# Experts two at a time, and a gather with a bound, in a routed-experts and attention kernel

## Chip, cores and metric

The kernel runs on one core of a Trainium2 chip. The metric is the device time of one execution in microseconds (us), median of several runs. The engines are PE (TensorE), DVE (VectorE), ACT (ScalarE), POOL (GpSimd) and SP (SyncE, which issues most DMAs); each works through its own list of instructions in order, and they wait for each other on semaphores.

## The reference

x has 8 x 256 = 2048 tokens of 256 numbers. A layer norm gives xn. An attention (with a layer norm of its own) and a feed-forward network both read xn, and the result is x + attention * silu(ffn). The part that this document is about is the routed half of the feed-forward network: 64 experts, hidden width 176, six experts a token.

```python
x = hidden_states.reshape(-1, orig_shape[-1])
router_logits = x @ gate_w.T
probs = jax.nn.softmax(router_logits, axis=-1)
topk_w, topk_idx = jax.lax.top_k(probs, K)
topk_w = topk_w / jnp.sum(topk_w, axis=-1, keepdims=True)
combine = jnp.sum(jax.nn.one_hot(topk_idx, E, dtype=x.dtype) * topk_w[..., None], axis=1)
h = jax.nn.silu(jnp.einsum('th,eih->tei', x, experts_w1))
y = jnp.einsum('tei,ehi->teh', h, experts_w2)
routed_out = jnp.einsum('teh,te->th', y, combine)
```

All arrays are fp32.

## The kernel before

Four stages follow each other. First the layer norm, the router and the lists: for each expert a list of 256 slots (`slot_token`), each slot with the number of a token, 0 where no token fills it. 2048 tokens with six experts each fill 12288 of the 64 x 256 = 16384 slots. Should an expert have more than 256 tokens, a second round would follow (`again`); with these inputs there is none. Second comes the experts' stage, third the gather of each token's six y rows, fourth, interleaved with the third, attention and the shared network.

In the experts' stage an expert is worked on as follows. POOL copies its column of the slot list to `idx_sb` (line 438) and gathers the x rows of the slots, 128 at a time, two indirect DMAs an expert, into `xg` (line 443). PE transposes them, four 128x128 blocks (line 1165), into a PSUM bank; ACT copies that to `xg_t` (line 574). PE multiplies with w1 ("up"): 128 of the 176 hidden rows in two matmuls of 256 columns (line 1176), the remaining 48 ("rest") in four matmuls of 128 columns, the first half of the slots to output partitions 0 to 47, the second half to 64 to 111 (line 1179), so that rest stands in 128 columns of the same bank. ACT takes the tanh of 384 columns (line 577), DVE makes silu of it (twice it, in `hid`, line 788). PE multiplies with w2 ("down"): for each half of the slots one matmul over 128 hidden rows (line 1189) and one over the rest (line 1190), again over 128 rows, where `w2r_sb` holds the 48 rows of w2 at the partitions of that half and zeros elsewhere. DVE copies y out of PSUM (line 795), SP stores both experts of a pair with one DMA, and loads the weights of a pair ahead.

PE's order is written by hand in `steps`: up of one expert, transposes of the next, down of the one before it, so that two experts are in flight and each wait lies behind the other expert's work. Loads, gathers and stores are double-buffered by pairs (`c` is the pair's buffer, `i` the expert in it). All loops of this stage are hardware loops with one body written out ahead. DVE also runs `finish` here (lines 805 to 828), which works out the weights and y rows of one tile of tokens for every four experts, in two parts, and in the first half of the stage the statistics for the attention's layer norm (line 870). After the last store POOL begins to gather y rows (line 502).

In the profile's rows most of these tiles share one name, `space_a`, since they lie in one piece of memory; `w_sb` is w1 or w2, `bank` is PSUM.

## Time and profile before

| what | value |
|---|---|
| runs | 471.38, 468.0, 471.12 us, median 471.12 |
| profiled execution, span | 468.2 us |
| PE busy | 400.5 us, 86% of the span |
| DVE / ACT / POOL busy | 282.0 / 155.5 / 263.2 us |
| experts' stage | from about 78 to 316 us |

The profile is of one execution. Busy time of an engine is the time in which at least one of its instructions runs; PE's matmuls are pipelined, so that the distance from start to start tells what one costs, not its duration. In a row an entry such as [1.23 <-PE bank L1190] is the engine's idle time before it and what ended it; `issue` stands for a wait that the profile can't put down to anything.

### The profile page before, as it was taken

How to read it: one execution, taken by the hardware profiler on the slowest of the kernel's cores; microseconds unless marked ns; L12 is line 12 of the kernel's file. 1: busy time of each engine (PE TensorE's matmuls, PEld its weight loads, DVE VectorE, ACT ScalarE, POOL GpSimd, SP SyncE). 2: the span in 40 equal slices, each digit the busy share in tenths (PEclk: the TensorE clock that was granted, in tenths of full speed). 3: DMA queues.
4: the chain of work that ended last, by engine and by line, in shares of the span. 5: the costliest groups of instructions: out<-in, count | busy, mean ns of one | idle time of the engine just before them, and what ended most of it. 6: DMA issues, size and time to landing. Idle time of an engine off the chain costs nothing.

```text
span 468.2 us, 8583 instructions
## 1 busy us (share of the span) xinstructions
PE 400.5 (86%) x2385; PEld 324.8 (69%) x2385; DVE 282.0 (60%) x934; ACT 155.5 (33%) x308; POOL 263.2 (56%) x353
## 2 busy tenths in 40 slices
PE   0986679999999999999999999995999998899020
PEld 0975567777777777777877777774888877687010
DVE  6599961465555656475554545453189677668436
ACT  2658722222233222222332222234344433422000
POOL 4523326666555555555555555502777777777772
PEclk9997998999999999999999999999899999989655
DMA  8560003688878787787878787742333433433341
GB/s 274 206 196 12 2 24 94 214 251 259 261 235 267 237 264 236 245 263 232 264 233 276 225 262 246 212 132 70 110 95 92 124 112 89 123 109 101 107 121 59
DMA packets 59894, 81.13 MB, mean 173 GB/s; under 512 B 6656, under 2 KB 52448, under 8 KB 59872
## 3 DMA queue, kind: packets, MB, share of 16 engines
q1 hardware_dynamic: 48416, 50.38, 34.5%
q0 software_dynamic: 10752, 29.37, 21.4%
q10 hardware_dynamic: 704, 1.12, 0.7%
q8 instruction: 10, 0.16, 0.1%
q14 instruction: 12, 0.10, 0.1%
HBM read 59.87 MB, written 20.97 MB: 173 GB/s over the span
## 4 chain that ended last, share of the span: by engine, by line
PE 61%; POOL 13%; issue 11%; DVE 8%; DMA 4%; ACT 1%; POOLq 0%; DVEq 0%; ACTq 0%
PE bank L1176 12%; PE bank L1189 12%; PE bank L1190 12%; POOL space_a L502 12%; PE bank L1165 8%; PE bank L1179 8%; DMA space_a<-y_rows,yi_sb 2%; PE bank L1271 2%; DVE space_b L963 2%; PE bank L1112 2%; PE bank L1091 1%; DVE space_b L741 1%; DVE space_a L743 1%; PE bank L1122 1%; PE bank L1280 1%
## 5 line engine op out<-in xcount | busy, mean ns | idle before, releaser
L443 POOL DMA_INDIRECT space_a<-xn_rows,idx_sb x128 | 122.9, 960 | 97.2 <-PE bank L1165 61.0
L502 POOL DMA_INDIRECT space_a<-y_rows,yi_sb x96 | 101.1, 1054 | 33.9 <-issue 26.8
L577 ACT ACTIVATE space_a<-bank 128x384 f32<-128x384 f32 x64 | 31.4, 490 | 165.8 <-PE bank L1179 165.8
L795 DVE COPY space_a<-bank 128x512 f32<-128x512 f32 x64 | 44.2, 690 | 60.6 <-PE bank L1190 59.9
L1189 PE MATMUL bank<-w_sb,space_a 128*128 128x256 f32 x256 | 76.5, 381 | 0.0
L1190 PE MATMUL bank<-w2r_sb,space_a 128*128 128x256 f32 x256 | 76.2, 379 | 0.0
L1176 PE MATMUL bank<-space_a,w_sb 128*128 128x256 f32 x256 | 66.2, 381 | 0.7 <-issue 0.7
L788 DVE SCALAR_TENSOR_TENSOR space_a<-space_a,bank 128x384 f32<-128x384 f32 x64 | 35.3, 551 | 45.8 <-ACT space_a L577 43.2
L1176 PEld LDWEIGHTS bank<-space_a,w_sb 128*128 128x128 f32 x256 | 48.7, 191 | 7.4 <-issue 0.9
L1190 PEld LDWEIGHTS bank<-w2r_sb,space_a 128*128 128x128 f32 x256 | 48.7, 190 | 6.5
L963 DVE SCALAR_TENSOR_TENSOR space_b<-space_a,wk_sb,space_b 128x256 f32<-128x256 f32 x92 | 38.6, 478 | 15.9 <-DMA space_a<-y_rows,yi_sb 15.8
L1189 PEld LDWEIGHTS bank<-w_sb,space_a 128*128 128x128 f32 x256 | 43.8, 191 | 3.5 <-issue 0.2
L1112 PE MATMUL bank<-xn_t,up_sb 128*128 128x256 f32 (+3 forms) x192 | 44.7, 383 | 0.0
L1165 PE MATMUL bank<-ident,space_a 128*128 128x128 f32 x256 | 42.5, 289 | 1.2 <-DMA space_a<-xn_rows,idx_sb 1.2
L1179 PE MATMUL bank<-space_a,w_sb 128*48 128x128 f32 x512 | 41.7, 284 | 0.0
L574 ACT COPY space_a<-bank 128x512 f32<-128x512 f32 x64 | 37.5, 586 | 8.6 <-PE bank L1165 4.5
L1179 PEld LDWEIGHTS bank<-space_a,w_sb 128*48 128x48 f32 x512 | 25.2, 123 | 21.5 <-issue 21.5
L1112 PEld LDWEIGHTS bank<-xn_t,up_sb 128*128 128x128 f32 (+1 forms) x192 | 34.0, 181 | 6.5 <-DVE hs L700 0.2
L1165 PEld LDWEIGHTS bank<-ident,space_a 128*128 128x128 f32 x256 | 27.1, 141 | 13.5 <-issue 11.9
L1122 PE MATMUL bank<-down_sb,hs 128*128 128x256 f32 (+1 forms) x96 | 24.5, 409 | 4.8 <-DVE hs L700 4.7
L1122 PEld LDWEIGHTS bank<-down_sb,hs 128*128 128x128 f32 (+1 forms) x96 | 19.3, 206 | 9.2 <-DVE hs L700 6.4
L824 DVE SCALAR_TENSOR_TENSOR f_hit<-f_key,f_top,f_round_w 128x64 f32<-128x64 f32 x96 | 21.0, 280 | 0.0
(146 smaller groups left out, 494.1 us busy)
## 6 DMA issues: line engine op xcount, KB each, us to landing
y_rows<-space_a SPq DMA_DIRECT2D x32, 512.0 KB, 4.2
w_sb<-in_w_t SPq DMA_DIRECT2D x32, 352.0 KB, 4.8
w_sb<-in_w_main SPq DMA_DIRECT2D x32, 256.0 KB, 2.9
w2r_sb<-in_w_rest SPq DMA_DIRECT2D x64, 96.0 KB, 3.2
x_all<-in_x_rows SPq DMA_DIRECT2D x4, 512.0 KB, 9.1
xn_rows<-xn_all SPq DMA_DIRECT2D x4, 512.0 KB, 3.1
space_a<-xn_rows,idx_sb POOLq DMA_INDIRECT x128, 3.9
out_rows<-space_b SPq DMA_DIRECT2D x8, 256.0 KB, 2.2
```

Source lines behind the costliest of these rows:

```text
L443: pool.indirect_dma_start(xg[c][i][:, h, :], None, xn_rows, bass.IndirectOffsetOnAxis(ap=idx_sb[c][i][:, h:h + 1], axis=0)).then_inc(xg_in ...
L502: pool.indirect_dma_start(yg[i][:, s, k, :], None, y_rows, bass.IndirectOffsetOnAxis(ap=yi_sb[i][:, s, k:k + 1], axis=0)).then_inc(yg_in[i ...
L574: act.copy(xg_t[i][:].rearrange("p c s -> p (c s)"), bank[i][:]).then_inc(xg_t_ready[i], 1)
L795: dve.tensor_copy(y_sb[c][:, i, :, :].rearrange("p s d -> p (s d)"), bank[4 + i][:]).then_inc(y_ready[i], 1)
L963: dve.scalar_tensor_tensor(out=ffn[:, s, :], in0=yg[i][:, s, k, :], scalar=wk_sb[:, s, k:k + 1], in1=extra[:, 2 * b + s, :] if in_extra(b) ...
L1112: ins = pe.matmul(dst[0:SW[m], part * S:(part + 1) * S], up_sb[:, k, part * SI + m * P:part * SI + m * P + SW[m]], xn_t[:, k, bass.ds(b * ...
L1122: ins = pe.matmul(dst[:, s * H:(s + 1) * H], hs[0:SW[m], m, s * P:(s + 1) * P], down_sb[0:SW[m], m, :], start=m == 0, stop=m == SC - 1)
L1165: ins = pe.transpose(bank[i][:, k * SLOTS + h * P:k * SLOTS + (h + 1) * P], xg[c][i][:, h, k * P:(k + 1) * P], ident[:])
L1176: pe.matmul(bank[2 + i][:, 0:SLOTS], w1_sb[c][:, i, k, 0:P], xg_t[i][:, k, :], start=k == 0, stop=k == HC - 1)
L1179: ins = pe.matmul(bank[2 + i][64 * h:64 * h + IR, SLOTS:SLOTS + P], w1_sb[c][:, i, k, P:I], xg_t[i][:, k, h * P:(h + 1) * P], start=k == 0 ...
L1189: pe.matmul(bank[4 + i][:, h * H:(h + 1) * H], hid[i][:, h * P:(h + 1) * P], w2_sb[c][:, i, :], start=True, stop=False)
L1190: ins = pe.matmul(bank[4 + i][:, h * H:(h + 1) * H], hid[i][:, SLOTS:SLOTS + P], w2r_sb[c][:, i, h, :], start=False, stop=True)
```

## The change

Three things are changed together. (1) PE works on the two experts of a pair together: up of both, transposes of both experts of the next pair, down of both. The rest of both experts stands in one bank: expert 0 in partitions 0 to 47, expert 1 in 64 to 111, each over 256 columns; tanh and silu are done over 256 columns for expert 0 and over 512 for expert 1 (its own 256 and the rest of both). The rest of the down product goes over the 48 rows of each expert alone, without the padding with zeros, and the narrow w2 is loaded once. Half of the copy of y moves from DVE to ACT, and one semaphore tells that a pair's y is done. (2) A slot without a token holds 2048, one past the last row, and the gather has a bound and leaves such slots out; slots alternate between the two gathers of an expert, and the y store writes two rows, 2 KB, at a time. (3) In the first round all loops of the stage are written out, and POOL gathers with the slot list itself as index, without a copy.

```diff
+            def up(c, n, m):
+                pe.wait_ge(w1_in[c], 16 * (m + 1))
+                for i in range(2):
+                    pe.wait_ge(xg_t_ready[i], n + 1)
+                    pe.wait_ge(hid_ready[i], n)
+                    for k in range(HC):
+                        ins = pe.matmul(bank[2 + i][:, 0:SLOTS], w1_sb[c][:, i, k, 0:P], xg_t[i][:, k, :], start=k == 0, stop=k == HC - 1)
+                    if i == 0:
+                        ins.then_inc(up_done[0], 1)
+                for k in range(HC):
+                    for i in range(2):
+                        ins = pe.matmul(bank[3][64 * i:64 * i + IR, SLOTS:2 * SLOTS], w1_sb[c][:, i, k, P:I],
+                                        xg_t[i][:, k, :], start=k == 0, stop=k == HC - 1, skip_group_check=True)
+                ins.then_inc(up_done[1], 1)
...
+            def down(c, n, m):
+                pe.wait_ge(w2_in[c], 48 * (m + 1))
+                for i in range(2):
+                    pe.wait_ge(hid_ready[i], n + 1)
+                    pe.wait_ge(y_ready[i], n)
+                    for h in range(2):
+                        pe.matmul(bank[4 + i][:, h * H:(h + 1) * H], hid[i][:, h * P:(h + 1) * P], w2_sb[c][:, i, :],
+                                  start=h == 0, stop=False, skip_group_check=True)
                 for h in range(2):
+                    for i in range(2):
+                        ins = pe.matmul(bank[4 + i][:, h * H:(h + 1) * H], hid[1][64 * i:64 * i + IR, SLOTS + h * P:SLOTS + (h + 1) * P],
+                                        w2r_sb[c][64 * i:64 * i + IR, :], start=False, stop=True, skip_group_check=True)
+                ins.then_inc(y_done, 1)
...
+                def pair(n, c, m, m_next, last=False):
+                    up(c, n, m)
                     if not last:
+                        transpose_x(1 - c, n + 1, m_next)
+                    down(c, n, m)
```

The other engines (`four` and `hidden` on DVE, `pair` on ACT, `gather_x` on POOL, `load_w2` and `store_y` on SP):

```diff
                     for u in range(2):
+                        n = n0 + 2 * t + u
+                        hidden(0, n)
                         if u:
                             finish(r, t, 0)
-                        hidden(1, n0 + 2 * t + u)
-                        y_evac(u, 0, n0 + 2 * t + u, m0 + t)
...
+                        hidden(1, n)
+                        if u:
+                            finish(r, t, 1)
+                        y_evac(u, n, m0 + t)
...
+                def pair(n, c, m, m_next, last=False):
+                    for i in range(2):
+                        tanh(i, n)
+                    if not last:
+                        for i in range(2):
+                            x_evac(1 - c, i, n + 1, m_next)
+                    y_evac(c, n, m)
...
+                    rows = [slot_token[:, h, e:e + 1] for h in range(2)]
...
                     pool.indirect_dma_start(xg[c][i][:, h, :], None, xn_rows,
-                                            bass.IndirectOffsetOnAxis(ap=idx_sb[c][i][:, h:h + 1], axis=0)).then_inc(xg_in[c][i], 16)
+                                            bass.IndirectOffsetOnAxis(ap=rows[h], axis=0),
+                                            bounds_check=T - 1, oob_is_err=False).then_inc(xg_in[c][i], 16)
...
+                for i in range(2):
+                    sp.dma_start(w2r_sb[c][64 * i:64 * i + IR, :],
+                                 w2_rest[bass.ds(2 * p + i, 1), :, :].rearrange("o p d -> p (o d)")).then_inc(w2_in[c], 16)
...
-                rows = y_rows[bass.ds(2 * p * SLOTS, 2 * SLOTS), :].rearrange("(o t p) d -> p o t d", o=2, p=P)
+                rows = y_rows[bass.ds(2 * p * SLOTS, 2 * SLOTS), :].rearrange("(o p t) d -> p o (t d)", o=2, p=P)
```

PE in the experts' stage before, one step of an expert and the first rows of the next; a row's end is the output shape and the count of equal matmuls:

```order
L1176 MATMUL bank<-space_a,w_sb 128x256 x2
L1179 MATMUL bank<-space_a,w_sb 48x128 x4
L1165 MATMUL bank<-ident,space_a 128x128 x4
L1189 MATMUL bank<-w_sb,space_a 128x256
L1190 MATMUL bank<-w2r_sb,space_a 128x256
L1189 MATMUL bank<-w_sb,space_a 128x256
L1190 MATMUL bank<-w2r_sb,space_a 128x256
L1176 MATMUL bank<-space_a,w_sb 128x256 x2
L1179 MATMUL bank<-space_a,w_sb 48x128 x4
```

PE at the same place after the change, one pair:

```order
L1205 MATMUL bank<-space_a,w_sb 128x256 x4
L1210 MATMUL bank<-space_a,w_sb 48x256 x4
L1193 MATMUL bank<-ident,space_a 128x128 x8
L1222 MATMUL bank<-w_sb,space_a 128x256 x4
L1226 MATMUL bank<-w2r_sb,space_a 128x256 x4
```

For two experts PE issues four rest matmuls of 256 columns (L1210) instead of eight of 128 (L1179), and the rest of the down product (L1226) stands together behind the main part instead of alternating with it.

ACT in the stage before, the copies of the transposes (L574) and the tanh (L577), with an instruction of the loop between:

```order
L574 COPY space_a<-bank 128x512
L577 ACTIVATE space_a<-bank 128x384
L574 COPY space_a<-bank 128x512
L575 REGISTER_ALU
L577 ACTIVATE space_a<-bank 128x384
```

ACT after, the tanh of both experts (L589), the copies of the next pair's transposes (L584) and the copy of y (L594):

```order
L594 COPY space_a<-bank 128x512
L589 ACTIVATE space_a<-bank 128x256
L589 ACTIVATE space_a<-bank 128x512
L584 COPY space_a<-bank 128x512 x2
L594 COPY space_a<-bank 128x512
```

The two tanhs stand together, and one copy of y a pair is new on ACT.

POOL at the beginning of the stage before, with what each instruction waits for:

```order
L438 COPY idx_sb<-slot_token 128x2 [waits xn_stored,slots_ready,xg_in00]
L443 DMA space_a<-xn_rows,idx_sb 128x256 [waits idx_ready00,xg_t_done00]
L443 DMA space_a<-xn_rows,idx_sb 128x256
L438 COPY idx_sb<-slot_token 128x2 [waits xg_in01]
L443 DMA space_a<-xn_rows,idx_sb 128x256 [waits idx_ready01,xg_t_done01]
L443 DMA space_a<-xn_rows,idx_sb 128x256
```

POOL there after:

```order
L450 DMA space_a<-xn_rows,slot_token 128x256 [waits xn_stored,slots_ready]
L450 DMA space_a<-xn_rows,slot_token 128x256 x7
L450 DMA space_a<-xn_rows,slot_token 128x256 [waits xg_in00,xg_t_done00]
L450 DMA space_a<-xn_rows,slot_token 128x256
L450 DMA space_a<-xn_rows,slot_token 128x256 [waits xg_in01,xg_t_done01]
```

The index copies are gone, and the first eight gathers follow each other without a wait.

## Rows read from the trace of the kernel before

**Rows 1.** Table by stretches: us, busy PE, PEld, DVE, ACT, POOL, clock, DMA share, GB/s.
```profile
160.00:220.00 60.00, 60.00 (x385) 47.67 (x384) 34.79 (x146) 17.21 (x32) 33.68 (x49) 1.00 0.80 249
```

**Rows 2.** Timeline of PE, one expert: start, us, engine, line, operation, count.
```profile
180.34 0.64 PE L1179 MATMUL bank<-space_a,w_sb 128*48 128x128 f32 x8
180.91 0.66 PE L1165 MATMUL bank<-ident,space_a 128*128 128x128 f32 x4
181.40 0.60 PE L1189 MATMUL bank<-w_sb,space_a 128*128 128x256 f32 x2
181.84 0.59 PE L1190 MATMUL bank<-w2r_sb,space_a 128*128 128x256 f32 x2
...
183.13 1.03 PE L1176 MATMUL bank<-space_a,w_sb 128*128 128x256 f32 x4
184.09 0.65 PE L1179 MATMUL bank<-space_a,w_sb 128*48 128x128 f32 x8
```

**Rows 3.** Line 1179 from 180 to 186 us: duration in ns, least/median/most.
```profile
L1179 PE MATMUL bank<-space_a,w_sb x16: 272/273/310, 180.3 to 184.5; 128*48 128x128 f32 x16
```

**Rows 4.** Groups by line and form: busy us, mean ns, idle before and releaser.
```profile
L574 ACT COPY space_a<-bank 128x512 f32<-128x512 f32 x64 | 37.5, 586 | 8.6 <-PE bank L1165 4.5
L577 ACT ACTIVATE space_a<-bank 128x384 f32<-128x384 f32 x64 | 31.4, 490 | 165.8 <-PE bank L1179 165.8
...
L696 DVE SCALAR_TENSOR_TENSOR hg<-tg,bank 128x256 f32<-128x256 f32 x16 | 6.7, 417 | 6.3 <-ACT tg L528 6.3
L528 ACT ACTIVATE tg<-bank 128x256 f32<-128x256 f32 x16 | 6.0, 372 | 8.5 <-PE bank L1112 8.5
L989 DVE SCALAR_TENSOR_TENSOR space_b<-space_b 128x512 f32<-128x512 f32 x8 | 5.5, 692 | 0.9
```

**Rows 5.** Waits, whole span: us in total, times, longest.
```profile
POOL space_a L443 <- PE bank L1165: 61.0, 46, 1.3
```

**Rows 6.** Timeline of DVE in the experts' stage: first and last of each part of finish.
```profile
183.94 0.28 DVE L818 SCALAR_TENSOR_TENSOR f_round_w<-f_q,round_q,f_w 128x64 f32<-128x64 int32 x1
...
186.04 0.26 DVE L828 TENSOR_SCALAR weight<-f_wk,f_inv 128x6 f32 x1
186.22 0.74 DVE L870 BATCH_NORM_STATS2 stats<-xn_all  x2
...
191.45 0.28 DVE L806 SCALAR_TENSOR_TENSOR f_w<-exp_all,chosen 128x64 f32 x1
...
192.48 0.22 DVE L815 TENSOR_TENSOR f_key<-f_k,expert_row 128x64 f32<-128x64 f32 x1
```

**Rows 7.** Timeline of POOL and PE at the beginning of the experts' stage.
```profile
64.38 0.19 POOL L438 COPY idx_sb<-slot_token 128x2 uint32<-128x2 uint32 x1 [13.86 <-issue]
65.67 1.22 POOL L443 DMA_INDIRECT space_a<-xn_rows,idx_sb  x1 [1.11 <-issue]
...
67.19 0.95 POOL L443 DMA_INDIRECT space_a<-xn_rows,idx_sb  x1 [0.30 <-issue]
...
69.15 0.97 POOL L443 DMA_INDIRECT space_a<-xn_rows,idx_sb  x1 [0.81 <-POOL idx_sb L438]
...
70.39 0.66 PE L1165 MATMUL bank<-ident,space_a 128*128 128x128 f32 x4 [1.22 <-DMA space_a<-xn_rows,idx_sb]
...
75.15 3.05 PE L1122 MATMUL bank<-down_sb,hs 128*128 128x256 f32 x12
...
78.04 1.03 PE L1176 MATMUL bank<-space_a,w_sb 128*128 128x256 f32 x4
```

**Rows 8.** Timeline at the end of the experts' stage, DVE and POOL.
```profile
316.04 0.69 DVE L795 COPY space_a<-bank 128x512 f32<-128x512 f32 x1 [1.04 <-PE bank L1190]
...
322.50 0.19 POOL L491 COPY yi_sb<-y_row 128x16 uint32<-128x16 uint32 x1 [21.28 <-SPq L365]
```

**Rows 9.** DMA issues of the page: count, KB each, median us to landing.
```profile
y_rows<-space_a SPq DMA_DIRECT2D x32, 512.0 KB, 4.2
...
w2r_sb<-in_w_rest SPq DMA_DIRECT2D x64, 96.0 KB, 3.2
```

More of the change, by code:

```diff
@@ L188, in gated_moe_attention @@
         xg = [[room(0, 2 * H).rearrange("p (s d) -> p s d", s=2) for _ in range(2)] for _ in range(2)]
[L189 to L190 removed]
+        hid = [room(0, (i + 1) * SLOTS) for i in range(2)]
+        th = [room(0, (i + 1) * SLOTS) for i in range(2)]
         xg_t = [room(0, HC * SLOTS).rearrange("p (c s) -> p c s", c=HC) for _ in range(2)]
@@ L278, in repeat @@
         def repeat(eng, r, count, body):
-            first = int(isinstance(r, int))
-            if first:
-                body(0)
-            with eng.Fori(first, count) as j:
-                body(j)
+            if isinstance(r, int):
+                for j in range(count):
+                    body(j)
+            else:
+                with eng.Fori(0, count) as j:
+                    body(j)
         def batches(body, eng):
@@ L337, in experts, with four @@
                 n0 = r * (E // 2)
-                with sp.Fori(0, E // 4 - 1) as j:
+                def four(j):
                     for c in range(2):
@@ L569, in _, with x_evac, tanh, y_evac @@
                 gate_tanh(1, (SC + m) % 2, m, bank[7 - m % 2])
[L571 removed]
+            def x_evac(c, i, n, m):
                 act.wait_ge(xg_t_done[c][i], m + 1)
[L573 removed]
+                act.wait_ge(up_done[1], n)
                 act.copy(xg_t[i][:].rearrange("p c s -> p (c s)"), bank[i][:]).then_inc(xg_t_ready[i], 1)
+            def tanh(i, n):
                 act.wait_ge(up_done[i], n + 1)
                 act.wait_ge(hid_ready[i], n)
[L577 to L585 removed]
+                act.activation(th[i][:], bank[2 + i][:, 0:(i + 1) * SLOTS], ACT.Tanh, scale=0.5).then_inc(th_ready[i], 1)
+            def y_evac(c, n, m):
+                act.wait_ge(y_done, n + 1)
+                act.wait_ge(y_stored[c], 16 * m)
+                act.copy(y_sb[c][:, 0, :, :].rearrange("p s d -> p (s d)"), bank[4][:]).then_inc(y_ready[0], 1)
+            def experts(r):
+                n0, m0 = r * (E // 2), r * (E // 4)
+                def pair(n, c, m, m_next, last=False):
[5 more added lines that the diff above has]
+                    y_evac(c, n, m)
+                def four(j):
+                    pair(n0 + 2 * j, 0, m0 + j, m0 + j)
+                    pair(n0 + 2 * j + 1, 1, m0 + j, m0 + j + 1)
+                for i in range(2):
+                    x_evac(0, i, n0, m0)
+                repeat(act, r, E // 4 - 1, four)
+                j = E // 4 - 1
+                pair(n0 + 2 * j, 0, m0 + j, m0 + j)
+                pair(n0 + 2 * j + 1, 1, m0 + j, None, last=True)
             def again(r):
@@ L665, in _ @@
             dve.memset(taken[:, :, K:8], PAD).then_inc(dve_const, 1)
-            for i in range(2):
-                dve.memset(w2r_sb[i][:], 0.0).then_inc(w2r_clear, 1)
-                dve.memset(bank[2 + i][:], 0.0).then_inc(dve_const, 1)
-            N_CONST = 4
+            dve.memset(bank[3][:], 0.0).then_inc(dve_const, 1)
+            N_CONST = 3
             ln = [0]
@@ L839, in place_slots @@
                 dve.wait_ge(own_step, n + 2)
-                with nc.allow_low_precision(reason="one number below 2048 among zeros"):
+                with nc.allow_low_precision(reason="one number of at most 2048 among zeros"):
                     dve.tensor_reduce(lists[:], own[:].rearrange("p (g e) -> p g e", e=EG), AX_X, ALU.add).then_inc(own_step, 1)
@@ L883, in experts @@
                     ins.then_inc(var2_ready, 1)
-                    with dve.Fori(NT // 2, NT - 1) as t:
+                    for t in range(NT // 2, NT):
                         four(t)
                 else:
-                    with dve.Fori(0, NT - 1) as t:
+                    with dve.Fori(0, NT) as t:
                         four(t)
-                four(NT - 1)
             def add_extra(r):
```

129 lines of the change are left out of this document (44 added, 85 removed).

## The prediction

> **What bounds the kernel now.** I first read the table by stretches [rows 1]. Between 160 and 220 us PE is busy all 60 us at the full granted clock (1.00, 2.4 GHz), while DVE is busy 34.8, ACT 17.2 and POOL 33.7 us. The DMA share is 0.80, high but not full. So the experts' stage, which runs from about 78 to 316 us, is PE's. The timeline of PE [rows 2] shows the same by its starts: one expert's group of rest matmuls (L1179) begins at 180.34 and the next expert's at 184.09. That is 3.75 us an expert, 7.50 us a pair, and 32 pairs make 240 us of the 468.2. No row between carries an idle time, so whatever shortens PE's own work shortens the stage, until another engine or a wait comes up.
>
> The same rows give a price for every kind of work, from start to start, in which the pipelined ends don't count. The eight instructions of L1179 take 0.57 us, the four transposes 0.49, the four groups of the down product 0.43 each (181.40, 181.84, ... 183.13), the four instructions of L1176 0.96. An fp32 matmul is two instructions, so one of 256 columns costs 0.43 us and one of 128 columns would cost 0.215. L1176's two matmuls are then 0.86 and 0.10 is left. L1179's four would be 0.86 one after another and take 0.57. Each of them lasts 273 ns by itself [rows 3]; the two column halves (output partitions from 0 and from 64) therefore run side by side, as two slots of 0.215, and 0.14 is left. I book the 0.10 ahead and the 0.14 as the cost of going into the narrow form and out of it; 0.06 of the transposes' 0.49 (four at 0.109 are 0.43) is of that kind too.
>
> **The change part by part, PE.** A pair now is two experts of 0.96 + 0.57 + 0.49 + 1.73 = 3.75, so 7.50. After the change:
> - Up, main: four matmuls of 256 columns as before, 1.72, and one step of 0.10 into the narrow form where there were two: 1.82.
> - Up, rest: four matmuls of 48 columns by 256, expert 0 to partitions 0 to 47 and expert 1 to 64 to 111 of bank 3. They are the same two column halves, so two slots of 0.43, and 0.14: 1.00. Before 1.14.
> - Transposes: eight together, 0.92. Before 0.98.
> - Down, main: four matmuls over 128 rows, 1.73. Unchanged.
> - Down, rest: before, four matmuls over 128 rows (hidden rows padded with zeros), 1.73. Now four over 48 rows each, expert 0 in rows 0 to 47, expert 1 in rows 64 to 111, into different banks. No row of before shows two row groups. Between both ends, wholly side by side (two slots, 0.86) and one after another (1.73), I take the first, since the nearest rows, the column halves of L1179, overlap wholly. With 0.10 + 0.14 for the form: 1.10.
>
> The sum is 1.82 + 1.00 + 0.92 + 1.73 + 1.10 = 6.57 us, 0.93 less a pair. Of this 0.63 hangs on the row groups running side by side. The Trainium skill's page "TensorE: Matmul & The Clock Gate", Part 3, gives 3.07 times for four row tiles, not 4 times. By that share two tiles would give 1.54 times, 1.12 us instead of 0.86, and as an estimate the pair would be 6.83. No run here has shown row tiles yet.
>
> **What the other engines must do in 6.57 us.** ACT: a tanh of 256 and of 512 columns, two copies of the transposes, and now half of the evacuation of y. A 256-column tanh is 0.37 and a 384-column one 0.49 [rows 4], so 0.61 for 512 (estimate); with three copies of 0.59 that is 2.75 us. DVE: 0.42 + 0.69 for the hidden product (256 and 512 columns) and 0.69 for its half of y [rows 4]; with both parts of `finish` and the statistics in every second pair, 1.25 + 2.36 + 0.74 [rows 6], some 6.2 us. POOL: a gather is 0.95 to 0.97 and the idle before one whose indices are there 0.30, so four are 5.0 us; the index copy and the wait behind it (0.19 and 0.81) go [rows 7]. It waits for PE's transposes now [rows 5], that is, it has room. DMA: the copies of the narrow w2 go from 2 x 96 to 96 KB a pair, the y store has packets of 2 KB for 1 KB, and 12288 of 16384 slots are filled (2048 tokens by 6 experts), so a quarter of the 512 KB of gathers falls away [rows 9]. At 249 GB/s a pair moves 1.87 MB now; 0.22 MB less in 6.57 us is 251 GB/s, the same load as now.
>
> **Waits that the new order makes.** The down product of expert 1 needs hidden 1, which needs the last rest matmul. From the start R of the rests: their last instruction ends at R + 1.07, tanh (0.61) ends at R + 1.73, the hidden product (0.69) at R + 2.45, and PE, after 0.90 of rests, 0.09 + 0.92 of transposes and 0.86 of expert 0's main product, wants it at R + 2.79, its weights one slot sooner at R + 2.57. There is 0.1 to 0.3 us to spare. `finish` part 0 (191.45 to 192.70, 1.25 us, [rows 6]) lies ahead of hidden 1 on DVE in every second pair: hidden 0 ends at about R + 0.1, so it is through by R + 1.4, before the tanh. Part 1 (183.94 to 186.30, 2.36 us) lies ahead of DVE's y copy: from R + 2.45 to R + 4.81, just when y is done (R + 4.8). What a late y copy delays is only the next pair's down product, some 3 us later. So nothing is booked for waits, with at most 0.3 us a pair (10 us) if these small margins are all gone.
>
> **Gather with a bound.** No row shows one. From below: nothing, or less than now, since there is less to move. From above: an extra pass over 128 indices is nearest to the 0.19 us copy of them [rows 7], 1.26 + 0.19 = 1.45 us from gather to gather. POOL would be the bound only from 6.57 / 4 = 1.64. I book nothing; the slack of the four is the cover.
>
> **Unrolled loops.** All engines' first round is written out. PE shows no idle at the present loop's turns [rows 2], so nothing is gained there; fetching more code has no row of before. I book nothing, since PE's straight-line stretch from 75.15 to 78.04 runs through [rows 7], and a cost would show as PE idle that nothing releases; it belongs to the margin of 0.3 us a pair above.
>
> **Start and end.** At the start the index copy and the wait behind it go, so the first gather begins some 1.1 us earlier than 65.67 [rows 7], at about 64.5. But both experts' x must now be transposed before pair 0: the fourth gather is issued by about 69.5 and lands 2.3 later (as 68.14 to 70.39 now), so transposes end at 72.4, the shared product (3.05 us, now at 75.15) at 75.5, and pair 0 starts at 75.5 to 76.5. From 76: 31 pairs at 6.57 and a last one without transposes (0.92 less) but with a wait of 0.7 for hidden 1 make 210, so the last down product ends at 286, against 316.0 now [rows 8]. Behind it the y copy stands behind `finish`, 0.4 later than now. The tail (copy, store, first gather of y at 322.5 and the POOL-paced last stage) moves as a block: 30.0 - 0.4, so 29.5 us less. The profiled execution's 468.2 becomes 438.7. The median of the runs shown is 471.1, 2.9 above it (one run has 468.0), so I forecast 442.
>
> **Rivals.**
> - Row groups overlap in part, or the margin of 0.1 to 0.3 us is lost: for it speaks that nothing shows the row form, and that the LDWEIGHTS of the rest now have 128 columns each, of which two must fit a slot; against it, that L1179 overlaps in full. Halfway, 0.43 us a pair, is 14 us: 456. The page's 3.07 of 4 is inside this: 0.26 by 32 is 8 us, 450 as an estimate. Chance 0.22.
> - Row groups don't overlap at all: a pair is 7.43 us, 32 by 0.07 is 2 us, and 469. Different banks speak against it. Chance 0.08.
> - Slower: the bound makes POOL the pace. At 1.88 us from gather to gather (7.50 / 4, 0.62 over today's 1.26) the gain is gone, and each 0.1 us more costs 128 by 0.1, 13 us; at 2.0, 256 us of stage for 240 and 487 in all. For it speaks only that the row is missing; against it, that today's gather handles 128 indices in 0.96, and that a check is less work than the address it guards. Chance 0.06.
>
> **Numbers.** The forecast has 0.62 and, by itself, 436 to 447 (start and end 1 us either way, DVE and ACT margins, and the 2.9 between runs). The remaining 0.02 is for what I don't see. The range takes in the partial overlap: 436 to 459. A measurement of this kernel can tell about 1% from no change: faster 0.85, within 1% 0.08, slower 0.07.
>
> **What would show it.** PE's timeline after: the two column-tiled and the two row-tiled groups of a pair at about 1.0 us each, start to start, and a pair every 6.6. If the second rest group takes 1.7 or more, row groups don't overlap. If a row of PE's main down product carries idle from DVE, the hidden-1 margin is gone. If gathers last over 1.3 us and PE waits for DMA into xg, the bound pays itself on POOL. The forecast is wrong if the stage still ends after 305 us.

## The result, and the profile after

The changed kernel takes 448.68 us (median of 4 runs, 448.03 to 450.47) against 470.2 before: a ratio of 0.956, 95% interval 0.951 to 0.961. It is faster, as forecast, by 21.5 us and not by 29; 448.7 lies in the range (436 to 459) and 1.7 above the likeliest case's own range (436 to 447). The profiled execution has a span of 448.6, where the working gave 438.7. These 9.9 us are what has to be explained.

In the experts' stage PE is busy all the time at the full granted clock, as in [rows 1]. The table by stretches of after (columns as there):

```profile
160.00:220.00 60.00, 60.00 (x359) 42.98 (x358) 30.61 (x139) 23.20 (x44) 35.82 (x36) 1.00 0.79 245
```

The timeline of PE, its weight loads (PEld), ACT and DVE over one pair of after (start, us, engine, line, operation, count; in brackets idle before it and what ended it):

```profile
180.42 1.07 PE L1210 MATMUL bank<-space_a,w_sb 128*48 128x256 f32 x8
181.43 1.09 PE L1193 MATMUL bank<-ident,space_a 128*128 128x128 f32 x8
181.54 0.60 ACT L589 ACTIVATE space_a<-bank 128x512 f32<-128x512 f32 x1 [1.49 <-PE bank L1210]
...
182.17 0.69 DVE L816 SCALAR_TENSOR_TENSOR space_a<-space_a,bank 128x512 f32<-128x512 f32 x1 [0.51 <-ACT space_a L589]
182.25 1.60 PEld L1222 LDWEIGHTS bank<-w_sb,space_a 128*128 128x128 f32 x8
182.35 1.89 PE L1222 MATMUL bank<-w_sb,space_a 128*128 128x256 f32 x8
...
184.18 0.73 PEld L1226 LDWEIGHTS bank<-w2r_sb,space_a 48*128 48x128 f32 x8 [0.33 <-issue]
184.18 1.14 PE L1226 MATMUL bank<-w2r_sb,space_a 48*128 48x256 f32 x8
185.24 1.99 PE L1205 MATMUL bank<-space_a,w_sb 128*128 128x256 f32 x8
187.16 1.07 PE L1210 MATMUL bank<-space_a,w_sb 128*48 128x256 f32 x8
...
191.98 2.00 PE L1205 MATMUL bank<-space_a,w_sb 128*128 128x256 f32 x8
```

From 185.24 to 191.98 a pair takes 6.74, against 7.50 in [rows 2] and 6.57 forecast. From start to start:

| part of a pair | before | forecast | after |
|---|---|---|---|
| up, main (L1205) | 1.92 | 1.82 | 1.92 |
| up, rest, two column halves (L1210) | 1.14 | 1.00 | 1.01 |
| transposes (L1193) | 0.98 | 0.92 | 0.92 |
| down, main (L1222) | 1.73 | 1.73 | 1.83 |
| down, rest, two row groups (L1226) | 1.73 | 1.10 | 1.06 |
| pair | 7.50 | 6.57 | 6.74 |

The row groups do lie side by side: eight instructions of two experts in 1.06, and their eight weight loads in 0.73. (The step into the row form, 0.10, was booked in the rest and shows in the main product ahead of it, as 1.83.) No row of PE here carries an idle time from ACT or DVE. A gather lasts 1005 ns (960 before), and the queue of the gathers moves less; from the page's groups and queues (count, busy us, mean ns, idle before; packets, MB, share):

```profile
L450 POOL DMA_INDIRECT space_a<-xn_rows,slot_token x128 | 128.7, 1005 | 96.6 <-issue 96.3
...
q0 software_dynamic: 10752, 25.20, 20.8%
```

Before, the queue moved 29.37 MB. The start of the stage in the timeline of after:

```profile
64.13 0.29 DVE L875 TENSOR_SCALAR slot_token<-bank 128x128 uint32<-128x128 f32 x1 [1.16 <-PE bank L1181]
...
65.87 1.27 POOL L450 DMA_INDIRECT space_a<-xn_rows,slot_token  x1 [15.68 <-issue]
...
72.84 1.12 PE L1193 MATMUL bank<-ident,space_a 128*128 128x128 f32 x4 [1.95 <-DMA space_a<-xn_rows,slot_token]
73.75 3.88 PE L1149 MATMUL bank<-down_sb,hs 128*128 128x256 f32 x12
77.47 1.89 PE L1205 MATMUL bank<-space_a,w_sb 128*128 128x256 f32 x8
```

The first pair begins at 77.47 (forecast 75.5 to 76.5, of which the sum took 76). And the end of the stage:

```profile
290.79 1.13 PE L1222 MATMUL bank<-w_sb,space_a 128*128 128x256 f32 x4 [0.36 <-DVE space_a L816]
...
291.85 1.14 PE L1226 MATMUL bank<-w2r_sb,space_a 48*128 48x256 f32 x8
...
298.16 1.09 PE L1289 MATMUL bank<-ident,space_a 128*128 128x128 f32 x4 [5.17 <-issue]
299.19 0.20 POOL L499 COPY yi_sb<-y_row 128x16 uint32<-128x16 uint32 x1 [19.66 <-SPq L367]
```

The last down product ends at 293.0 (forecast 286, before 316.0). Then PE stands idle for 5.17 us before the attention's first transposes (L1289), where the kernel before has this row:

```profile
317.66 0.63 PE L1262 MATMUL bank<-ident,space_a 128*128 128x128 f32 x4 [1.66 <-issue]
```

So the 9.9 us are: 1.5 at the start (77.47 for 76), 5.3 in 31 pairs (0.17 each), 0.2 in the last pair, and 2.9 behind it (155.6 from its end to the end of the span, where 152.7 were forecast).

### The profile page after: what moved, and what is told of

Its sections match the earlier page's. It is cut to its first block, busy times and chain, and to the rows that moved or that the text cites. A ratio compares the mean times of both kernels' runs of the same rounds, so it can differ in the third digit from the quotient of the medians.

```text
span 448.6 us, 7233 instructions
## 1 busy us (share of the span) xinstructions
PE 380.1 (85%) x2129; PEld 292.6 (65%) x2129; DVE 258.4 (58%) x899; ACT 170.7 (38%) x340; POOL 260.3 (58%) x289
## 3 DMA queue, kind: packets, MB, share of 16 engines
q0 software_dynamic: 10752, 25.20, 20.8%
## 4 chain that ended last, share of the span: by engine, by line
PE 63%; issue 12%; DVE 9%; POOL 9%; DMA 4%; ACT 1%; POOLq 0%; DVEq 0%; ACTq 0%
PE bank L1205 14%; PE bank L1222 12%; PE bank L1226 8%; POOL space_a L510 8%; PE bank L1193 7%; PE bank L1210 7%; PE bank L1139 4%; PE bank L1149 3%; DMA space_a<-y_rows,yi_sb 2%; PE bank L1298 2%; DVE space_b L990 2%; PE bank L1118 2%; PE bank L1307 2%; DVE space_b L769 1%; DVE space_a L771 1%
## 5 line engine op out<-in xcount | busy, mean ns | idle before, releaser
L450 POOL DMA_INDIRECT space_a<-xn_rows,slot_token x128 | 128.7, 1005 | 96.6 <-issue 96.3
L816 DVE SCALAR_TENSOR_TENSOR space_a<-space_a,bank 128x256 f32<-128x256 f32 x64 | 35.4, 554 | 53.5 <-ACT space_a L589 52.7
L1205 PE MATMUL bank<-space_a,w_sb 128*128 128x256 f32 x256 | 63.7, 392 | 0.0
L1222 PE MATMUL bank<-w_sb,space_a 128*128 128x256 f32 x256 | 60.9, 380 | 0.4 <-DVE space_a L816 0.4
L589 ACT ACTIVATE space_a<-bank 128x256 f32<-128x256 f32 x64 | 31.4, 490 | 66.1 <-PE bank L1210 47.7
L1205 PEld LDWEIGHTS bank<-space_a,w_sb 128*128 128x128 f32 x256 | 46.2, 190 | 15.2 <-issue 10.3
L1222 PEld LDWEIGHTS bank<-w_sb,space_a 128*128 128x128 f32 x256 | 46.1, 191 | 6.0 <-DVE space_a L816 0.8
L823 DVE COPY space_a<-bank 128x512 f32<-128x512 f32 x32 | 22.1, 691 | 47.3 <-PE bank L1226 47.3
L594 ACT COPY space_a<-bank 128x512 f32<-128x512 f32 x32 | 18.8, 587 | 70.2 <-PE bank L1226 70.2
L1193 PE MATMUL bank<-ident,space_a 128*128 128x128 f32 x256 | 35.7, 282 | 2.8 <-DMA space_a<-xn_rows,slot_token 2.8
L1193 PEld LDWEIGHTS bank<-ident,space_a 128*128 128x128 f32 x256 | 27.7, 142 | 15.8 <-issue 12.4
L1226 PE MATMUL bank<-w2r_sb,space_a 48*128 48x256 f32 x256 | 36.3, 402 | 0.0
L584 ACT COPY space_a<-bank 128x512 f32<-128x512 f32 x64 | 34.5, 588 | 3.6 <-PE bank L1193 3.6
L1210 PE MATMUL bank<-space_a,w_sb 128*48 128x256 f32 x256 | 34.3, 389 | 0.0
L1226 PEld LDWEIGHTS bank<-w2r_sb,space_a 48*128 48x128 f32 x256 | 22.1, 186 | 12.0 <-issue 10.6
L1210 PEld LDWEIGHTS bank<-space_a,w_sb 128*48 128x48 f32 x256 | 13.8, 122 | 16.1 <-issue 10.6
```

What stands on the lines that cost most here:

```text
L450: pool.indirect_dma_start(xg[c][i][:, h, :], None, xn_rows, bass.IndirectOffsetOnAxis(ap=rows[h], axis=0), bounds_check=T - 1, oob_is_err= ...
L584: act.copy(xg_t[i][:].rearrange("p c s -> p (c s)"), bank[i][:]).then_inc(xg_t_ready[i], 1)
L816: dve.scalar_tensor_tensor(out=hid[i][:], in0=th[i][:], scalar=1.0, in1=bank[2 + i][:, 0:(i + 1) * SLOTS], op0=ALU.add, op1=ALU.mult).then ...
L1193: ins = pe.transpose(bank[i][:, k * SLOTS + h * P:k * SLOTS + (h + 1) * P], xg[c][i][:, h, k * P:(k + 1) * P], ident[:])
L1205: ins = pe.matmul(bank[2 + i][:, 0:SLOTS], w1_sb[c][:, i, k, 0:P], xg_t[i][:, k, :], start=k == 0, stop=k == HC - 1)
L1210: ins = pe.matmul(bank[3][64 * i:64 * i + IR, SLOTS:2 * SLOTS], w1_sb[c][:, i, k, P:I], xg_t[i][:, k, :], start=k == 0, stop=k == HC - 1, ...
```

## The experiments

My theory from these rows: the 0.17 a pair is the price of entering and leaving the narrow forms on matmuls that have 128 columns of weights; the 5.17 is a wait for the last copies of y (`y_ready`) that the change puts ahead of the branch over the second round; the start is late because of the order there. The rivals: the bound on the gather costs time; the row groups, new here, bring less than they seem; POOL's gathers of y set the end.

**Waiting later for y (e1_wait_late).** The wait goes behind the branch and the first batch's products.

```diff
-                for i in range(2):
-                    pe.wait_ge(y_ready[i], n0 + E // 2)
+                if not isinstance(r, int):
+                    for i in range(2):
+                        pe.wait_ge(y_ready[i], n0 + E // 2)
...
             scores_of(0)
+            for i in range(2):
+                pe.wait_ge(y_ready[i], E // 2)
```

> The changed kernel with one edit: PE's wait for the last copies of y (y_ready) stands behind the branch over the second round and behind the first batch's products instead of ahead of the branch. Theory 1 (the new wait holds PE's sequencer, so that the branch over the code of the second round, and the fetch behind it, begin only when y is copied; the last stage goes by PE's first transposes of z): PE's idle time between the last down product and those transposes falls from 5.17 us to between 1.7 and 2.2, the transposes begin 3 us earlier, the clock doesn't fall in the stretch behind, and the time is 3 to 5 us less, about 445. Theory 2 (the last stage goes by POOL's gathers of y, which begin at 299.19 in the changed kernel): the idle time may fall, and the time stays at 448 to 449.

Measured: 447.34, ratio 0.953 (0.950 to 0.956). Its timeline at the end of the stage:

```profile
295.79 0.66 PE L1290 MATMUL bank<-ident,space_a 128*128 128x128 f32 x4 [1.76 <-ACT space_a L629]
```

The idle time falls from 5.17 to 1.76, near the 1.66 of before: it was the wait's place. Of the 3.4 us the median shows some 1.7 (0.953 against 0.9567 of the repeated kernel below), and the two intervals overlap. In the profiled execution the first pair began 1.0 later than in after (78.49), with the shared product ahead of it at half the full clock (0.50), and from the first transposes to the end of the span it took 151.2 us against 150.4. Both lie within what executions of one order differ by (see e6, and the section on why). So the idle time that goes is shown, and what it is worth in time isn't shown by this run alone.

**No branch (e5_no_again).** The branch over the second round, which these inputs don't need, and its code are left out; the wait stays.

```diff
-            with eng.If(n > SLOTS):
-                with eng.Fori(1, ROUNDS) as r:
-                    with eng.If(n > r * SLOTS):
-                        again(r)
```

> The changed kernel without the branch and the code of the second round (which these inputs don't need, so nothing of their result is left out; an expert with over 256 tokens would not be served). In the changed kernel PE idles 5.17 us behind the last down product; moving its wait for y behind the branch left 1.76. Theory 1 (the branch, taken only when y is copied, costs the fetch of far code, some 3.4 us behind the wait): the idle time is 2.0 us, the copy of y (0.9) and ACT's first z (1.1), with the wait where it is; the time is 1 to 2 us less, about 447. Rival (the idle time belongs to the wait itself and to ACT's z, which stands behind the copy of y): the idle time stays at about 5 us and the time at 448.7.

Measured: 446.06, ratio 0.951 (0.947 to 0.955). The same place in its timeline:

```profile
294.20 0.72 PE L1285 MATMUL bank<-ident,space_a 128*128 128x128 f32 x4 [1.88 <-ACT space_a L625]
```

1.88 with the wait in place: the 3.3 us are neither the wait alone nor the branch alone, but the branch that comes after the wait. Before, the waits ahead of the branch are for x and the hidden product only, so PE could go through it while the last y was being copied. The time has 0.951 against 0.957 of the repeated kernel, with intervals that overlap. (The Trainium skill's page "Runtime: NRT & Kernel Launch", section "Instruction fetch mechanics", says that a taken branch to code that isn't already fetched stalls until it is; the 3.3 us fit that. The DMA view of after has three packets of the instruction queues within PE's idle time, from 293 to 298, and e5 has none from 291 to 298; e1, with 1.76 of idle, has three from 293 to 296. Which engine's code they bring isn't shown.)

**Late gathers of y (e8_late_gather).** POOL clears some unused memory, 3 us, ahead of the first gather of y.

```diff
             pool.wait_ge(rounds_done, 1)
+            pool.memset(own[:], 0.0)
+            for w in w1_sb:
+                pool.memset(w[:], 0.0)
+            for w in w2_sb:
+                pool.memset(w[:], 0.0)
```

> The changed kernel with POOL clearing 3456 columns that nobody reads any more (some 3 us) ahead of its first gather of y, so that the last stage's gathers begin 3 us later and all else is as it was. Theory 1 (in the changed kernel the last stage's first batches go by PE's chain, which begins 1.0 us ahead of the gathers where it was 4.9 before the change): the time rises by at most 1 us, to 449.5. Theory 2 (the last stage is paced by the gathers from the first one on, as the prediction had it): 3 us more, 451.7.

Measured: 450.76, ratio 0.962 (0.958 to 0.966), against 0.957 of the changed kernel; the intervals overlap. Its timeline:

```profile
296.71 1.08 PE L1294 MATMUL bank<-ident,space_a 128*128 128x128 f32 x4 [5.04 <-issue]
...
300.80 0.20 POOL L504 COPY yi_sb<-y_row 128x16 uint32<-128x16 uint32 x1
```

The gathers begin 4.1 us behind PE's transposes instead of 1.0, and from these transposes to the end of the span it takes 152.1 (448.8 less 296.71) instead of 150.4. The other eleven executions took 149.1 to 151.2 there, the kernel before among them with 150.5, though its gathers begin 4.8 behind PE's transposes. By the ratios the time rose by 2.4 us, between the two theories. So what a later gather costs stays open.

**No bound (e2_no_bound).** Empty slots hold token 0 again, and the gather has no bound (of the edit, the gather).

```diff
-                                            bass.IndirectOffsetOnAxis(ap=rows[h], axis=0),
-                                            bounds_check=T - 1, oob_is_err=False).then_inc(xg_in[c][i], 16)
+                                            bass.IndirectOffsetOnAxis(ap=rows[h], axis=0)).then_inc(xg_in[c][i], 16)
```

> The changed kernel without its second part: an empty slot holds token 0 again, and the gather has no bound. Theory 1 (the gather is hidden behind PE): within 1 us of the changed kernel's 448.7; a gather is 0.96 us again instead of 1.005, software DMA moves 29.4 MB instead of 25.2, and PE's period of a pair stays 6.74. Theory 2 (the left-out rows free DMA time that PE's loads need): the period rises and the time is over 452. Theory 3 (the bound's 0.045 us a gather is on the path): 128 of them, 443.

Measured: 448.51, ratio 0.955 (0.953 to 0.958), the same as after. The gathers in its groups by line, and its table by stretches:

```profile
L450 POOL DMA_INDIRECT space_a<-xn_rows,slot_token x128 | 121.6, 950 | 101.9 <-issue 101.3 <-PE bank L1191 0.6
```
```profile
160.00:220.00 60.00, 60.00 (x357) 42.73 (x355) 31.52 (x146) 22.99 (x44) 34.14 (x36) 1.00 0.83 263
```

The bound costs POOL 55 ns a gather (1005 for 950) and saves the DMA engines a few per cent (0.79 for 0.83 of their time, 245 for 263 GB/s). Neither reaches the end: the bound and the empty slots bring nothing that can be measured. (That slots alternate and that y is stored 2 KB at a time stays as it is in e2.)

**Rest over 128 rows in the new order (e3_wide_rest).** w2's narrow part is padded with zeros again, so that the down product's rest runs over all rows (of the edit, the product).

```diff
-                        ins = pe.matmul(bank[4 + i][:, h * H:(h + 1) * H], hid[1][64 * i:64 * i + IR, SLOTS + h * P:SLOTS + (h + 1) * P],
-                                        w2r_sb[c][64 * i:64 * i + IR, :], start=False, stop=True, skip_group_check=True)
+                        ins = pe.matmul(bank[4 + i][:, h * H:(h + 1) * H], hid[1][:, SLOTS + h * P:SLOTS + (h + 1) * P],
+                                        w2r_sb[c][:, i, :], start=False, stop=True, skip_group_check=True)
```

> The changed kernel with the rest of the down product over all 128 rows again: the narrow w2 is kept padded with zeros for each expert (cleared at the start, as before the change), the order of work is that of the change. Theory 1 (two row groups run wholly side by side, four slots of 0.216, and going into that form and out of it costs 0.39): a pair loses 0.86 + 0.39 and gets 1.73, so 6.74 + 0.48 = 7.22, 32 times 0.48 is 15 us, 464. Rival (row groups gain only in part, most of the gain came from the new order of the experts): under 455.

Measured: 463.42, ratio 0.990 (0.987 to 0.994). One pair of its timeline, from 182.38 to 189.59, is 7.21:

```profile
182.38 1.89 PE L1208 MATMUL bank<-space_a,w_sb 128*128 128x256 f32 x8
...
186.13 1.89 PE L1225 MATMUL bank<-w_sb,space_a 128*128 128x256 f32 x8
187.86 1.89 PE L1229 MATMUL bank<-w2r_sb,space_a 128*128 128x256 f32 x8
189.59 0.59 PE L1208 MATMUL bank<-space_a,w_sb 128*128 128x256 f32 x2
```

The rest costs 1.73, and the main product ahead of it (L1225) 1.73 and not 1.83, since no change of form follows. The row groups are worth 0.47 a pair and 15 us of the 21.5, with their changes of form paid. The other 0.29 a pair, from 7.50 to 7.21, come with the new order; the written-out loops weren't taken back by themselves.

**Column groups first (e4_rest_first).** In `up` the rest goes ahead of the main product, so that the row form and the column form of two pairs stand side by side.

```diff
                     pe.wait_ge(hid_ready[i], n)
-                    for k in range(HC):
-                        ins = pe.matmul(bank[2 + i][:, 0:SLOTS], w1_sb[c][:, i, k, 0:P], xg_t[i][:, k, :], start=k == 0, stop=k == HC - 1)
-                    if i == 0:
-                        ins.then_inc(up_done[0], 1)
                 for k in range(HC):
...
-                ins.then_inc(up_done[1], 1)
+                for i in range(2):
+                    for k in range(HC):
+                        ins = pe.matmul(bank[2 + i][:, 0:SLOTS], w1_sb[c][:, i, k, 0:P], xg_t[i][:, k, :], start=k == 0, stop=k == HC - 1,
+                                        skip_group_check=True)
+                    ins.then_inc(up_done[i], 1)
```

> The changed kernel with the two column-tiled matmul groups of the up product ahead of its main part, so that PE goes from the row form straight into the column form, three changes of form a pair instead of four. Theory 1 (each change of form costs 0.09 us and the weights load of the matmul behind it, which can't be loaded ahead: 0.04 for 48 columns, 0.10 for 128, 0.06 for a transpose): row to column 0.13, column to full (main part) 0.20, full to row 0.20, in sum 0.53 instead of 0.67; a pair is 6.60, the time 4.5 us less, 444. Rival (going into and out of the row form costs 0.2 each by itself, column forms 0.14): 0.20 + 0.14 + 0.20 = 0.54, as much, but the first main matmul of the up product comes 0.15 after the last rest slot and not 0.20, and the row to column step takes 0.20 and not 0.13. Rival 2 (hidden 1 comes too late when the main part ends the up product): PE idles on DVE ahead of expert 1's main down product, and the pair stays at 6.7 or more.

Measured: 446.64, ratio 0.952 (0.949 to 0.954). Two pairs of its timeline:

```profile
180.07 2.02 PE L1222 MATMUL bank<-w_sb,space_a 128*128 128x256 f32 x8
182.02 1.13 PE L1226 MATMUL bank<-w2r_sb,space_a 48*128 48x256 f32 x8
183.09 1.07 PE L1206 MATMUL bank<-space_a,w_sb 128*48 128x256 f32 x8
184.09 1.99 PE L1210 MATMUL bank<-space_a,w_sb 128*128 128x256 f32 x8
...
186.79 1.89 PE L1222 MATMUL bank<-w_sb,space_a 128*128 128x256 f32 x8
188.61 1.14 PE L1226 MATMUL bank<-w2r_sb,space_a 48*128 48x256 f32 x8
```

From L1226 at 182.02 to the next at 188.61 it is 6.59, 0.15 less than after, with the same matmuls: order alone has this price. Every second pair is 6.71, since the second expert's hidden product now comes late: the main down product lasts 2.02 and not 1.89 there, and its start-to-start time is 1.95 and not 1.82. The view by line (least, median and most ns) tells the theory from its first rival:

```profile
L1210 PE MATMUL bank<-space_a,w_sb x16: 379/379/483, 184.1 to 192.3; 128*128 128x256 f32 x16
L1193 PE MATMUL bank<-ident,space_a x16: 272/273/273, 179.7 to 192.9; 128*128 128x128 f32 x16
L1222 PE MATMUL bank<-w_sb,space_a x16: 379/379/483, 180.1 to 188.3; 128*128 128x256 f32 x16
```

Behind the column form the first main matmul of up (L1210) lasts 0.10 longer, as it did behind the row form, so the 0.10 doesn't belong to the row form. None of the transposes is longer than the others now (330 ns for the first in after), as no change of form stands ahead of them. And the main down product (L1222) has a matmul 0.10 longer without any change of form, where it had to wait for the hidden product.

**Expert 1 first as well (e9_swap).** As e4, and expert 1 goes ahead of expert 0 in up, tanh, the hidden product and down, so that the longest tanh and hidden product, those of expert 1, are begun first (`for i in (1, 0)` on PE and ACT; on DVE:)

```diff
-                        hidden(0, n)
                         if u:
                             finish(r, t, 0)
                         hidden(1, n)
+                        hidden(0, n)
```

> The changed kernel with the column-tiled groups first and expert 1's main product ahead of expert 0's, with neither the moved wait nor the moved shared product. Theory (a change of form costs 0.09 and the weights load behind it, and hidden 1 has room when its product comes first): 6.59 in every pair, 0.15 by 32 is 4.7 us less than the changed kernel, so 0.010 less in the ratio to before and about 444. Rival (what PE gains in the stage is given back in the last stage, which the early gathers set): less than 2 us.

Beside it the changed kernel ran again:

> The changed kernel once more, without an edit, so that the experiments of 1 to 3 us can be held against a time with as many rounds as theirs: 448 to 449, pairs of 6.74, PE idle of 5.17 us behind the last down product. Where the profiled executions' first pair starts should differ by a few tenths from 77.47 if it follows the order of instructions, and by up to 3 us if it follows where the clock falls in that stretch (the experiments that leave the start as it is had 74.2 to 78.5).

Measured: 445.33 (0.948, 0.946 to 0.951) for e9, a pair of 6.60 in the mean, and 449.35 (0.957, 0.954 to 0.959) for the changed kernel: 4.0 us by 0.14 a pair (31 by 0.14 is 4.3). The order's price is confirmed in time as well.

**Shared product between the first transposes (e6_shared_between).** The second expert's x comes late at the start, so PE does the shared product ahead of its transposes.

```diff
-                transpose_x(0, n0, m0)
+                transpose_x(0, n0, m0, (0,))
                 if isinstance(r, int):
                     shared_down(1, bank[6])
+                transpose_x(0, n0, m0, (1,))
```

> The changed kernel with one step moved: the shared down product stands between the transposes of the first pair's two experts, where PE waits 1.95 us for the second expert's gather. Theory 1 (the start of the first pair is set by gathers, then transposes, then the shared product in a row): the first pair starts 1.5 to 1.9 us earlier than 77.47, and the time is as much less, 447. Rival (the start is set by the clock, which falls in this stretch whatever the order: 3.88 us for the shared product that takes 2.6 at the full clock): the start stays within 0.7 us.

Measured: 446.2, ratio 0.952 (0.949 to 0.955). Its start:

```profile
70.97 2.86 PE L1149 MATMUL bank<-down_sb,hs 128*128 128x256 f32 x12
...
74.42 1.97 PE L1205 MATMUL bank<-space_a,w_sb 128*128 128x256 f32 x8
```

The first pair begins at 74.42 and not at 77.47. The wait of 1.95 for the second expert's gather is gone, and 0.31 of it comes back in the first pair, whose transposes wait for a gather at 78.28. The shared product is shorter too, but that isn't shown to be the order's doing. In after it lasts 3.88, and in the repeated run of the same kernel 4.44, where the table by stretches has a granted clock of 1.00 ahead of it, with PE busy 5.2 of 8 us, and 0.57 while it runs:

```profile
66.00:74.00 8.00, 5.17 (x28) 3.90 (x27) 2.52 (x6) 1.99 (x5) 6.26 (x6) 1.00 0.25 71
74.00:78.00 4.00, 4.00 (x12) 3.23 (x11) 0.00 (x0) 0.33 (x1) 2.99 (x3) 0.57 0.33 94
```

In e6 it lasts 2.86; the clock there from 70 to 75 is 1.00. But in e8, with the order of after, the clock stays at 1.00 as well:

```profile
73.55 2.76 PE L1154 MATMUL bank<-down_sb,hs 128*128 128x256 f32 x12
```

Over the nine profiled executions with that order the shared product lasts 2.76 (e2, e3, e8) to 5.31 (e1), and the first pair begins at 74.28 (e3) to 78.49 (e1), so 74.42 alone proves little; and the interval of the ratio overlaps that of the repeated kernel (0.954 to 0.959).

**All together (e7_combined).** e1, e6 and e9 in one kernel.

> Three edits of the changed kernel together: PE's wait for y behind the branch, the shared product between the first transposes, and the column-tiled groups first, now with expert 1's main product ahead of expert 0's in up and in down, tanh and hidden product in the same order, and the first part of the weights ahead of both on DVE. With the groups first alone a pair took 6.59 us, and 6.71 in every second pair, where hidden 1 came 0.13 late. Theory 1 (that 0.13 is hidden 1 behind the first part of the weights on DVE): every pair takes 6.59. The stage is 31 by 0.15, 4.7 us shorter than in the changed kernel, the start 1.5 and the end 1 to 2 us: 441. Rival (the 0.13 belongs to the change of form): pairs at 6.65 on the mean, and 443.

Measured: 440.55, ratio 0.940 (0.937 to 0.943), faster than both kernels. Its timeline:

```profile
180.06 1.07 PE L1206 MATMUL bank<-space_a,w_sb 128*48 128x256 f32 x8
...
186.65 1.07 PE L1206 MATMUL bank<-space_a,w_sb 128*48 128x256 f32 x8
...
287.30 0.66 PE L1291 MATMUL bank<-ident,space_a 128*128 128x128 f32 x4 [1.76 <-ACT space_a L629]
```

Every pair between 90 and 280 us is 6.59 or 6.60, and PE is idle for 1.76 at the end. The gains add up: by the ratios, against 0.9567, e9 is worth 4.0 us, e6 2.2 and e1 1.7, in sum 7.9; e7 is worth 7.8. Of these only e9 and e7 lie clear of the repeated kernel's interval.

## Why the prediction was right or wrong

- **PE bounds the stage**: right, 60.00 of 60 us before and after.
- **Row groups side by side** (the term on which 0.63 a pair hung): right. The rest of both experts takes 1.06 for 1.73, and putting the padding back (e3) gives up 15 us. The rivals of partial and of no overlap fall. The share that I weighed against it, 3.07 for four row tiles (the Trainium skill, "TensorE: Matmul & The Clock Gate", Part 3), doesn't show for two: eight instructions fill four slots of 0.216, which is 0.86, and the other 0.20 belongs to the change of form.
- **The other terms of the pair**: right. e3, without the row form, has the main part of up at 1.82, its rest at 1.00 and the transposes at 0.93 (182.38, 184.20, 185.20, 186.13), within 0.01 of what was booked.
- **The cost of a change of form**: this is the mis-sized term, 5.3 of the 9.9 us. For the row form I booked 0.24 a pair, the price of the column form as [rows 2] shows it in L1176 and L1179. It costs 0.40: 0.10 ahead of it (down main 1.83), 0.20 in it (1.06 for four slots of 0.216), and 0.10 behind it, in the next `up` (1.92 with its own step into the column form, where I had 1.82). The view by line (least, median and most ns) of after shows what is missing; the most is the first matmul behind a change:

```profile
L1205 PE MATMUL bank<-space_a,w_sb x9: 378/380/484, 185.2 to 192.0; 128*128 128x256 f32 x9
L1210 PE MATMUL bank<-space_a,w_sb x8: 379/380/417, 187.2 to 187.9; 128*48 128x256 f32 x8
L1193 PE MATMUL bank<-ident,space_a x8: 272/273/330, 188.2 to 189.0; 128*128 128x128 f32 x8
L1226 PE MATMUL bank<-w2r_sb,space_a x16: 375/376/481, 184.2 to 191.7; 48*128 48x256 f32 x16
```

  It lasts 0.10 longer in L1205 and L1226, 0.06 in L1193 and 0.04 in L1210, on top of 0.09 to 0.10 that every change costs ahead of it (L1222, ahead of the row form: 1.83 for eight slots of 0.216). The extra goes by the time that the weights take to load, 0.190 and 0.187 us in L1205 and L1226, 0.141 in L1193 and 0.124 in L1210; each time it is some 0.085 less than that. Two of these lines:

```profile
L1226 PEld LDWEIGHTS bank<-w2r_sb,space_a x16: 183/187/188, 184.2 to 191.5; 48*128 48x128 f32 x16
L1193 PEld LDWEIGHTS bank<-ident,space_a x8: 139/141/143, 188.2 to 188.9; 128*128 128x128 f32 x8
```

  In the timeline of after the loads of L1222, with no change of form ahead, begin at 182.25, 0.10 before its matmuls; those of L1226 begin together with its matmuls, at 184.18, with 0.33 idle ahead. So across a change the weights aren't loaded ahead. e4 has the same 0.10 in L1222 without a change of form, where a wait kept its load back. What the 0.09 to 0.10 are made of stays open. (The Trainium skill, "TensorEngine Tiling (Array Packing)", "Key Properties", says that changing the tiling mode drains the engine; the rows agree with a cost at each change.) In [rows 2] the narrow form entered had weights of 48 columns, so the price of entering with 128 couldn't be read there. e4 and e9 put the row form of one pair and the column form of the next side by side, save one step out to full weights, and get 0.14 to 0.15 a pair back.
- **Margins of ACT and DVE**: right. tanh of 512 columns takes 0.60 (0.61 estimated), the hidden product 0.69; PE never waits in the stage, and 0.36 in the last pair (0.7 booked). e4 shows how thin it is: with hidden 1 wanted earlier, it is late by 0.13 in every second pair, where `finish` lies ahead of it.
- **Bound on the gather**: right. 1.005 and 0.30 idle make 1.31 us, under the 1.64 at which POOL would have been the pace; the rival that ends slower falls. Without the bound the time is the same (e2).
- **Start**: 1.5 us later than the 76 of the sum in this execution, in two steps, of which the second is partly chance. I let the first gather begin 1.1 earlier because the index copy goes. It begins at 65.87, 1.45 behind the slot list's last write (64.13 + 0.29), and before it was 65.67 [rows 7], 1.46 behind the same write, which is this row of DVE's timeline of before:

```profile
63.92 0.29 DVE L847 CAST slot_token<-bank 128x128 uint32<-128x128 f32 x1 [0.65 <-PE bank L1154]
```

  So taking the copy away made nothing earlier; what POOL does in the 1.45 stays open. And I took 3.05 for the shared product, which lasts 3.88 here with the clock down, and 2.76 in e2, e3 and e8 with the clock up. Over the nine executions with this order the first pair begins at 74.28 to 78.49, so 76 lies among them.
- **"The tail moves as a block"**, set by POOL: wrong by 2.9 us. POOL's gathers of y begin 23.3 earlier (299.19 for 322.50, [rows 8]), PE's first transposes 19.5 (298.16 for 317.66), and the end 19.6: it moved with PE and not with POOL. Over the twelve profiled executions (before, after and the ten runs), from these transposes to the end of the span it takes 149.1 to 151.2 us, and 152.1 where POOL was delayed (e8); from POOL's first gather of y it takes 145.7 to 149.8. That PE alone sets the end isn't shown. What delayed PE was a wait that the change adds and that I didn't cost: I looked for waits in the pair's own loop and not behind it. e1 and e5 show that it costs 3.3 us of PE's idle time, as the branch then lies behind it.

The sign and the main mechanism stand; two prices at the seams, one of a form and one of a wait, took a quarter of the gain. The range reached up to 459 for a partial overlap of the row groups, which didn't happen: that 448.7 lies in it, and not in the 436 to 447 of the case that did, owes something to luck.

## What to carry to other kernels

Cost a change of tiling form at the matmul that follows it, by the time that its weights take to load, and put narrow forms next to each other; two groups like those here can then be taken at full overlap. When a loop's work gets shorter, read what stands between its last instruction and the next stage on the bounding engine: a wait ahead of a branch lays both end to end. A transfer that is already covered is worth nothing when it becomes smaller.

## What the runs showed of the hardware

- Two fp32 row groups of 48 rows overlap wholly: 1.06 us for eight instructions of 256 columns, changes of form included, where eight one after another take 1.73 (e3). Their weight loads overlap too: eight of 0.187 us in 0.73.
- Across a change of tiling form weights weren't loaded ahead. A change cost 0.13 us (weights of 48 columns behind it, 0.09 + 0.04) to 0.19 (128 columns, 0.09 + 0.10), and 0.15 ahead of the transposes.
- An indirect DMA with a bound leaves out the rows past it: 25.20 MB for 29.37 on its queue, for 55 ns of POOL time per 128 indices.
- The granted clock fell twice behind a stretch in which PE stood idle: at the start (above; but not in e2, e3 and e8, with the same order), and at the end, where after PE's 5.17 us of idle the attention's first products ran at half the full clock:

```profile
300.00:304.00 4.00, 3.64 (x9) 2.90 (x10) 0.00 (x0) 1.28 (x3) 3.00 (x3) 0.50 0.23 66
```

  Before, at that place (316 to 322), it was 1.00.

  It fell also with the short idle time (e1: 0.66 from 296 to 301), so the long wait isn't its only cause; and the way to the end was as long at either clock (150.4 and 150.5 us from the transposes), so it cost nothing that shows.
